# Four layers on one core: seven experts' and layer 3's second projections as seven block products

## The diff under test

The second projections of experts 0 to 6 and of all eight stages of layer 3 become seven block products (a to g) with sums on VectorE, parts copied by ScalarE, and weight sums by GpSimd. The last expert and layer 2 keep the plain product. Groups 2 and 3 of the slot numbers move into the second projections of experts 0 and 1, with VectorE's and GpSimd's work for them. GpSimd's sums for layer 3 start after the first input of layer 2's feed-forward.

```diff
+            def pool_second_sums(g, Q, n, u):
+            b11, b12, b21, b22 = second_blocks(Q, u)
+            t1, t2, t4 = Q.extra2[u]
+            nc.gpsimd.tensor_tensor(t1, b12, b11, ALU.subtract).then_inc(done.sem, 1)
+            after(g, done, 8 * n + 5)
+            nc.gpsimd.tensor_tensor(b12, b22, b12, ALU.subtract).then_inc(done.sem, 1)
+            nc.gpsimd.tensor_tensor(t2, b22, t1, ALU.subtract).then_inc(done.sem, 1)
+            after(g, done, 8 * n + 7)
+            nc.gpsimd.tensor_tensor(t4, b21, t2, ALU.subtract).then_inc(done.sem, 1)
...
 # pe_ff
+            def second(t, u, late_group):
...
+                def part(bank, h, at, w, first=True):
+                    for k in range(4):
+                        ins = nc.tensor.matmul(bank[:, 0:P], h[:, k, at:at + P], w[:, k, :], start=first and k == 0,
+                                               stop=k == 3, skip_group_check=True)
+                    ins.then_inc(done, 1)
+                bank_a, bank_c, bank_d = ([ps[:, 0:512], ps[:, 512:1024]] for ps in (psS, psP, psO))
+                low, high = Q.hid[:, 0:4, :], Q.hid[:, 4:8, :]
+                for m in range(2):
...
+                    part(bank_a[m], low, P * m, b11)
...
+                for m in range(2):
+                    part(bank_c[m], high, P * m, b21)
+                after(pe, Q.s["f_sum"], 8 * (t if Q.kind == "moe" else 0) + 8)
+                after(pe, *Q.summed(t, "s1", 1))
+                for m in range(2):
+                    part(bank_d[m], s1, P * m, t1)
+                after(pe, *Q.summed(t, "s2", 0))
+                for m in range(2):
+                    after(pe, *Q.part(t, "q1", m))
+                    part(bank_a[m], s2, P * m, t2, False)
+                after(pe, *Q.summed(t, "s3", 0))
+                for m in range(2):
+                    after(pe, *Q.part(t, "q2", m))
+                    part(bank_a[m], low, 256 + P * m, t3, False)
+                if late_group:
+                    after(pe, *Q.summed(t, "y11", 1))
+                    pe_slot_sums(pe, late_group)
+                after(pe, *Q.summed(t, "s4", 0))
+                for m in range(2):
+                    after(pe, *Q.part(t, "q3", m))
+                    part(bank_a[m], high, 256 + P * m, t4, False)
+                    after(pe, *Q.summed(t, "y22", m))
+                    part(bank_d[m], s4, P * m, b22, False)
...
             def step(t, u, ahead):
-                late_slots = Q.kind == "moe" and t == 0
-                if late_slots:
-                    pe.wait_ge(rt["slots"], 3)
+                late_group = t + 2 if Q.kind == "moe" and t < 2 else 0
                 hidden(t, u, ahead)
-                if late_slots:
-                    pe_slot_sums(pe, 3)
...
-                result(t, u)
+                if t < Q.seconds:
+                    second(t, u, late_group)
+                else:
+                    result(t, u)
+                if late_group:
+                    pe_slot_turn(pe, late_group)
 
             turn(0, 0)
             turn(0, 1)
-            if Q.kind == "moe":
-                pe_slot_sums(pe, 2)
-                pe_slot_turn(pe, 2)
...
 # dve_ff
+            def second_sums(t):
...
+                nc.vector.tensor_tensor(s1[:, 2:4, :], a21[:, 2:4, :], a22[:, 2:4, :], ALU.add).then_inc(done, 1)
+                after(v, *Q.summed(t, "s1", 1))
+                nc.vector.tensor_tensor(s2, s1, a11, ALU.subtract).then_inc(done, 1)
+                nc.vector.tensor_tensor(a21, a11, a21, ALU.subtract).then_inc(done, 1)
+                after(v, *Q.summed(t, "s2", 0))
+                nc.vector.tensor_tensor(s4, a12, s2, ALU.subtract).then_inc(done, 1)
...
+            def second(t, u, ahead):
+                if Q.kind == "moe":
+                    after(v, *Q.part(t, "h12", 1))
+                second_sums(t)
+                if ahead and Q.kind == "l3":
+                    block(t, "y11", 0)
+                    block(t, "y11", 1)
+                    modulate(t + 1, 1)
+                    block(t, "y22", 0)
+                    block(t, "y22", 1)
+                    mix_input()
+                else:
+                    if ahead:
+                        mix_input()
+                    block(t, "y11", 0)
+                    block(t, "y11", 1)
+                    block(t, "y22", 0)
+                    block(t, "y22", 1)
+                block(t, "y12", 0)
+                block(t, "y12", 1)
+                finish(t, u)
...
             def hidden_two(t, ahead):
-                late = Q.kind == "moe" and t == 0
-                if late:
-                    dve_hot_b(3)
+                if Q.kind == "moe" and t < 2:
+                    dve_hot_a(2 + t)
+                    dve_hot_b(2 + t)
...
-            else:
-                dve_hot_a(2)
-                dve_hot_b(2)
-                dve_hot_a(3)
             norm(0, 0)
             modulate(0)
...
 # act_ff
+            def second(t):
...
+                for name, product, r, lo in (("q1", "b", 0, 0), ("q2", "d", 0, P), ("q3", "e", 2, P), ("y21", "g", 2, 0)):
+                    for m in range(2):
+                        after(a, *Q.product(t, product, m))
+                        nc.scalar.activation(Q.y[:, r + m, lo:lo + P], psS[:, 512 * m:512 * m + P], ACT.Copy
+                                             ).then_inc(s["f_part"].sem, 1)
...
 # pool_moe
                 pool_weight_sums(g, Q, n, n % 2)
+                if n < Q.seconds:
+                    pool_second_sums(g, Q, n, n % 2)
...
             pool_hot(g, 1)
-            pool_hot(g, 2)
             gather(1)
-            pool_hot(g, 3)
+            after(g, Q.s["f_h"], 1)
             for t in range(NG):
+                if t < 2:
+                    pool_hot(g, 2 + t)
...
 # gpsimd, between layers 2 and 3
             following(g, "l2")
+            after(g, Q["l2"].s["f_h"], 1)
             g.wait_ge(ld["l3"], 80)
             pool_weight_sums(g, Q["l3"], 0, 0)
+            pool_second_sums(g, Q["l3"], 0, 0)
```

More of the change, by code:

```diff
@@ L1296, in __init__ @@
                     extra = [[spare.take(512) for _ in range(3)] for _ in range(2)]
+                    self.extra2 = [[spare.take(4, P) for _ in range(3)] for _ in range(2)]
+                    self.mix2 = [spare.take(4, 256) for _ in range(2)]
+                    self.mix2.append(r2[:, 8192:9216].rearrange("p (a b) -> p a b", b=256))
                 elif kind == "l2":
@@ L1306, in __init__ @@
                     extra = [[spare.take(F) for _ in range(3)]] * 2
+                    self.extra2 = [[spare.take(4, P) for _ in range(3)]] * 2
+                    self.mix2 = [spare.take(4, 256) for _ in range(3)]
+                    self.y = spare.take(4, D)
                 if kind == "l3":
@@ L1314, in __init__ @@
                 self.M = 4 if kind == "l3" else 2
-                self.s = signals("f_xn f_a f_h f_y f_done" + {"moe": "", "l2": " f_yt f_bk", "l3": ""}[kind], NG)
+                self.s = signals("f_xn f_a f_h f_done" + {"moe": "", "l2": " f_yt f_bk", "l3": ""}[kind], NG)
                 if kind == "l3":
@@ L1327, in __init__ @@
                                   ).split()
[L1328 to L1331, removed]
+                self.s |= signals("f_y", {"moe": 1, "l2": NG, "l3": 0}[kind])
+                self.seconds = 0
+                if kind != "l2":
+                    self.seconds = NG - 1 if kind == "moe" else NG
+                    self.products += "b0 b1 a0 a1 c0 c1 d0 d1 e0 e1 g0 f0 g1 f1".split()
+                    if kind == "l3":
+                        self.sums.insert(self.sums.index("c12_3"), "s1_0")
+                    else:
+                        self.sums.append("s1_0")
+                    self.sums += "s1_1 s2_0 s3_0 s4_0 y11_0 y11_1 y22_0 y22_1 y12_0 y12_1".split()
+                    self.parts += "q1_0 q1_1 q2_0 q2_1 q3_0 q3_1 y21_0 y21_1".split()
+                absent = (NG - self.seconds) if kind != "l2" else 0
+                self.s |= signals("f_product", NG * len(self.products) - absent * 14)
+                self.s |= signals("f_summed", NG * len(self.sums) - absent * 11)
+                self.s |= signals("f_part", NG * len(self.parts) - absent * 8)
+                self.s |= signals("f_sum", {"moe": 4 * E8 + 4 * (E8 - 1), "l2": 4, "l3": 8}[kind])
                 if kind == "moe":
@@ L1379, in pool_weight_sums, with second_blocks @@
             nc.gpsimd.tensor_tensor(s3, a11, a21, ALU.subtract).then_inc(done.sem, 1)
-            after(g, done, 4 * n + 1)
+            after(g, done, 8 * n + 1)
             nc.gpsimd.tensor_tensor(a21, a21, a22, ALU.add).then_inc(done.sem, 1)
-            after(g, done, 4 * n + 2)
+            after(g, done, 8 * n + 2)
             nc.gpsimd.tensor_tensor(s2, a21, a11, ALU.subtract).then_inc(done.sem, 1)
-            after(g, done, 4 * n + 3)
+            after(g, done, 8 * n + 3)
             nc.gpsimd.tensor_tensor(s4, a12, s2, ALU.subtract).then_inc(done.sem, 1)
```

(139 more changed lines are left out.)

## The program it belongs to

```python
# layer 1: 8 experts, each takes its 512 best rows of 4096
gate = softmax(tok @ Wgate.T); vals, idx = top_k(gate.T, 512)
g = _ln(tok[idx_flat], mlp_g, mlp_b).reshape(512, 8, 256)
y = gelu_tanh(einsum('ked,ehd->keh', g, fc1s) + b1s)     # hidden: 1024
y = (einsum('keh,edh->ked', y, fc2s) + b2s) * w[..., None]
tok = tok.at[idx_flat].add(y.reshape(-1, 256))
# layer 2
x = x + g_mlp * (gelu(modulate(layernorm(x)) @ W1 + b1) @ W2 + b2)
# layer 3
nx = ada_rmsnorm(x)
x = x + (gelu(nx @ w_gate) * (nx @ w_up)) @ w_down
```

## Baseline

| | |
|---|---|
| time, median of 3 runs | 2720.74 us (2714.67 to 2722.98) |
| profiled execution | 2719.1 us, span 2716.9 us |
| mean granted TensorE clock | 0.961 of full speed |
| TensorE matmuls busy | 2491.5 us (92%) |
| VectorE busy | 1742.9 us (64%) |
| ScalarE busy | 1191.5 us (44%) |
| GpSimd busy | 495.9 us (18%) |

### One profiled run, no edit

The page is one execution under the profiler, slowest core; times in us unless marked ns, Lnnn a source line. Parts: engine busy times, 40 slices in busy tenths (PEclk is TensorE's granted clock), DMA queues, the critical chain, the costliest instruction groups (busy, mean ns, idle before and its releaser), DMA issues.

```text
span 2716.9 us, 63322 instructions
## 1 busy us (share of the span) xinstructions
PE 2491.5 (92%) x25441; PEld 1941.4 (71%) x25441; DVE 1742.9 (64%) x3876; ACT 1191.5 (44%) x2456; POOL 495.9 (18%) x472
## 2 busy tenths in 40 slices
PE   6998799999999847997999999996999699879999
PEld 5876466666666636886888888885666587668888
DVE  5888778888887675553554555445555498955554
ACT  5886455555555502341333323332333477623322
POOL 1333001001001115553110111011000265500000
PEclk9999899999999958998999999997999899989999
DMA  6000000000000042454000000000000133200000
GB/s 214 3 3 2 20 23 31 23 23 31 23 23 31 13 134 84 116 138 131 12 0 0 0 0 0 0 1 1 1 1 0 40 111 111 94 8 8 16 16 16
DMA packets 72144, 102.21 MB, mean 38 GB/s; under 512 B 10864, under 2 KB 50288, under 8 KB 71472
## 3 DMA queue, kind: packets, MB, share of 16 engines
q1 hardware_dynamic: 65840, 91.46, 10.5%
q0 software_dynamic: 6144, 8.56, 1.7%
HBM read 67.20 MB, written 32.80 MB: 37 GB/s over the span
## 4 chain that ended last, share of the span: by engine, by line
PE 79%; DMA 7%; DVE 6%; issue 2%; ACT 2%; POOL 2%; SPq 1%; DVEq 0%; POOLq 0%; ACTq 0%
PE psW L322 17%; PE psW L315 9%; PE psP L1405 8%; PE psS L1540 8%; DMA rotated<-work 6%; PE psP L437 4%; PE psP L430 4%; PE psS L1532 4%; PE psO L1405 4%; PE psW L529 3%; PE psS L381 3%; PE psO L414 3%; PE psO L346 2%; PE psP L397 2%; PE psW L1405 2%
## 5 line engine op out<-in xcount | busy, mean ns | idle before, releaser
L322 PE MATMUL psW<-r,work 128*128 128x512 f32 x1024 | 481.7, 604 | 1.0 <-DVE work L773 1.0
L1270 POOL TENSOR_TENSOR work<-work 128x512 f32<-128x512 f32 x128 | 132.0, 1042 | 1135.4 <-DVE work L807 1135.3
L322 PEld LDWEIGHTS psW<-r,work 128*128 128x128 f32 x1024 | 181.0, 191 | 162.1 <-issue 156.5
L315 PE MATMUL psW<-work,r 128*128 128x128 f32 x2048 | 243.5, 278 | 1.0 <-DVE work L773 1.0
L315 PEld LDWEIGHTS psW<-work,r 128*128 128x128 f32 x2048 | 234.8, 193 | 3.5 <-DVE work L773 1.4
L1540 PE MATMUL psS<-r,work 128*128 128x256 f32 x992 | 216.8, 380 | 0.4 <-ACT slots L2311 0.4
L1405 PE MATMUL psP<-work,r 128*128 128x256 f32 x768 | 191.8, 387 | 17.2 <-DVE work L1615 16.5
L1540 PEld LDWEIGHTS psS<-r,work 128*128 128x128 f32 x992 | 188.5, 191 | 25.2 <-ACT slots L2311 0.5
L1184 ACT ACTIVATE work<-work 128x512 f32<-128x512 f32 x128 | 80.1, 626 | 276.5 <-DVE work L786 276.5
L1785 ACT ACTIVATE work<-psP 128x512 f32<-128x512 f32 x64 | 38.2, 597 | 362.5 <-PE psP L1405 362.5
L1405 PEld LDWEIGHTS psP<-work,r 128*128 128x128 f32 x768 | 148.2, 194 | 41.7 <-issue 10.6
(11 more groups left out here) (309 smaller groups left out, 5070.4 us busy)
## 6 DMA issues: line engine op xcount, KB each, us to landing
r<-in_l_fc SPq DMA_DIRECT2D x16, 1024.0 KB, 6.6
rotated<-work SPq DMA_DIRECT2D x60, 256.0 KB
work<-mod_rows SPq DMA_DIRECT2D x64, 128.0 KB, 2.8
work<-rotated SPq DMA_DIRECT2D x30, 256.0 KB
r<-in_l_w SPq DMA_DIRECT2D x2, 3072.0 KB, 14.5
x<-in_x SPq DMA_DIRECT2D x8, 512.0 KB, 9.8
gather_table<-work SPq DMA_DIRECT2D x32, 128.0 KB, 1.8
moe_sum<-work SPq DMA_DIRECT2D x32, 128.0 KB, 1.7
```

Source lines behind the costliest of these rows:

```text
L315: ins = nc.tensor.matmul(ps[:, q * P:(q + 1) * P], w[:, k, lo + q * P:lo + (q + 1) * P], L.hT[:, k, :], start=(k == 0), stop=(k == KC - 1))
L322: ins = nc.tensor.matmul(ps[:, 0:width], L.hT[:, k, :], w[:, k, lo:lo + width], start=(k == 0), stop=(k == KC - 1))
L1270: nc.gpsimd.tensor_tensor(E, E, halves(L.rs)[i].unsqueeze(2).broadcast_to([P, 8, N]), ALU.mult).then_inc(L.s[f"prob{i}"].sem, 1)
```

## Timing with the edit

Slower: a run takes 0.77% more time than it did.

The changed kernel takes 2742.69 us (median of 5 runs, 2736.81 to 2744.08) against 2718.53 us of the kernel before (5 runs, 2714.67 to 2722.98): ratio 1.0077, 95% interval 1.0059 to 1.0094. It is slower by 0.8%, and outside the range that was given.

The account below looks back on a forecast made before the run. TensorE was taken to bound both changed feed-forwards. Terms -17 + 4 + 14 - 6 + 3 - 2 + 1 gave -3 us at about 115 ns, -10 us near 109 ns; leaning there, 2712 us, range 2690 to 2736.

Parts of the forecast that it names:

- The pace of the products: Second projections in 15 stages: 112 instructions of 128 columns at 109 to 119 ns, 12.2 to 13.3 us instead of 13.81.
- The forecast saving of 17 us: TensorE time saved by the second projections over 15 stages, 0.5 to 1.6 us each, from a range of 8 to 24 us.
- 0.5 us of waiting per stage: Layer 3: products wait for VectorE's added sums, allowed at 0.5 us per stage, 4 us in all.
- The waits among the experts: Second projections of seven experts: f waits behind sums stretched by GpSimd, 1 to 3.5 us each, say 2, 14 us together.
- The start of the experts: TensorE's 7.16 us wait for the first input shrinks without GpSimd beside its sum; about 6 us saved.
- The 3 us that the moved slot numbers were to give back: Slot numbers moved into stages 0 and 1 of the experts give back 3 us, an estimate.
- Layer 2: Start of layer 2: gains about 2 us, an estimate.
- The sentence on the slower side: Strongest way to slower: GpSimd stretches every sum of seven experts, 3.5 us waiting each, products at 119 ns; about 2735 us.

## Afterwards

### Why the prediction was wrong

Forecast were 2712 us and a slight gain; measured were 2742.69 us, a ratio of 1.0077 (1.0059 to 1.0094) to the kernel before. The main cause: GpSimd's new weight sums run beside VectorE's sums and stretch them, so that in the stages of experts 2 to 5 the block product f on TensorE waits 4.1 to 5.1 us (in that of expert 1 the slot numbers, which stand ahead of f there, wait 3.4 us for the y blocks, VectorE's sums that finish blocks of the output), and behind the wait TensorE goes on at half its clock. With those GpSimd sums made small for experts 2 to 6 (almost no data, the same instructions and waits) the kernel took 2714.16 us, 28.5 us less and 0.9972 of the kernel before; with the experts' second projections plain and the rest of the change kept, 2704.40 us, 0.9927 of it.

The same kernels divide the 40.4 us that the stages of experts 0 to 6 lost together. With the sums made small these stages lost 10.25 us, and with plain projections 3.13 us. So 30.15 us go with the data of the second weight sums, 3.13 us are the moved slot numbers alone (3.05 us of it in the stages of experts 0 and 1), and 7.12 us come from the block products without that data: 4.12 us in expert 1's stage and 3.25 us in expert 5's, while the rest nearly cancels.

Point by point:

- **The pace of the products** was forecast at 109 to 119 ns for an instruction of 128 columns. Measured were 112 ns (sixteen in 1.79 us), so 112 of them take 12.5 us where the plain projection took 13.81. (The forecast saving of 17 us was put down to 115 ns; it is that of 113 ns.) In layer 3, where 0.5 us of waiting per stage had been allowed, 0.6 us is waited, 0.41 us of it for one VectorE sum, and a second projection takes 13.16 us, 0.65 us less. Layer 3's feed-forward is shorter by 4.94 us. This step held.
- **The waits among the experts** were put at 1 to 3.5 us, 2 us as the likely value, against a saving of 1.1 us (17 us over 15 stages). This is the step that failed. Expert 3's second projection takes 20.82 us instead of 13.81. Its first 88 instructions would take 9.8 us at 112 ns but take 15.54, so 5.7 us are waits, 4.11 of them for f; the last 24 take 5.28 us where 2.7 would do. 5.7 + 2.6 less the 1.3 us that the pace saves makes the 7.0 us that the second projection lost. The mechanism had been named, and also that f stands behind the four sums of the next input. Two things were wrong. The stretching was mis-sized: with eight GpSimd sums, three of those four sums fall beside one, at 1.37 to 1.49 us instead of 0.42, behind three sums of 1024 elements that take 2.2 to 2.3 us instead of 1.22. And the clock was left out, a term put at nothing: the granted clock in the stretch behind the wait was 0.50.
- **That GpSimd is the cause**, and not VectorE's longer queue, is shown twice. Expert 6, whose successor needs no second sums, has the same VectorE queue, waits 0.37 us and takes 27.16 us where experts 2 to 5 take 33.75 to 34.73. With the sums made small, expert 3's stage took 27.27 us with a wait of 0.38 us. The same run shows that the clock follows the wait: without it the products behind f run at 112 ns. It also shows that GpSimd's sums for the first projection can do the same: in expert 5's stage they began 2.16 us after the first block product instead of 0.26 to 0.57, stretched VectorE's sum s4 to 2.28 us and an input sum to 1.49, and f waited 2.13 us.
- **The order on VectorE has its part.** With the y blocks moved ahead of the next input's sums, GpSimd unchanged, f did not wait, and the kernel took 2726.92 us (ratio 1.0024). The rest went to the next input: gathered rows came late behind GpSimd's eight sums, and TensorE waited 3.70 us in one stage and 5.35 us in another.
- **Moving GpSimd's sums behind the scatter** helped only in part (2733.66 us, the wait of f 2.10 us): they then ended just before the other four began, and all eight still lay on the second projection.
- **The start of the experts** was forecast at 6 us less; it is 9.36 us less. The wait for the first input fell from 7.16 to 3.47 us, and a group of slot numbers left the path. The 3 us that the moved slot numbers were to give back came out as 3.05 us where the experts' projections are plain. With the block products they cost more: in expert 1's stage GpSimd's work for the slot numbers and its first weight sum stretched the first half of VectorE's sum s1 to 2.54 us instead of 0.69, and product c waited 1.96 us for s1.
- **Layer 2** was to gain 2 us. The wait of its first transposes fell from 13.56 to 5.94 us, because GpSimd's sums for layer 3 no longer run beside VectorE there: four small VectorE operations that took 1.57 to 2.38 us beside them take 0.18 to 0.19 us now. Of that, 2.67 us were lost again within the feed-forward, which now runs beside them: four VectorE operations that normalise the second input took 6.65 us instead of 1.75. Timelines of TensorE, before and then after:

```profile
1884.47 1.94 PE L1397 MATMUL psW<-consts,work 128*128 128x128 f32 x8 [13.56 <-DVE work L757]
```

```profile
1910.93 1.94 PE L1432 MATMUL psW<-consts,work 128*128 128x128 f32 x8 [5.94 <-DVE work L757]
```

- **The sentence on the slower side** named this mechanism, with 3.5 us per expert and 2735 us. (The terms written for it add up to about 2737 us, just past the range that was given.) The sign and the place were right, the size too small, for want of the clock; it should have had the larger weight, since the trace of before already showed VectorE's sums at two to three times their length.

The Trainium skill, page "SBUF — State Buffer", section "Who interferes with whom", says that a VectorE instruction with two SBUF inputs contends with a GpSimd instruction that reads SBUF. The same page of the Trainium skill, section "SBUF: two separate sides", says that whichever of the two starts first holds the shared port pair for the whole instruction while the other is blocked. The trace agrees: sums of two SBUF tiles grow from 0.42 to 1.4 us and from 1.22 to 2.2 us beside GpSimd's sums, while the modulation, which reads PSUM and column constants, takes 1.65 us for its pair beside GpSimd in the trace of after, as in that of before. A pair of long sums takes 2.2 us, 0.3 us less than the two take one after the other (1.22 and 1.27).

What stays open: even without the second sums' data the experts did not gain. Stages 2 to 4 and 6 took 27.0 to 27.3 us against 26.78 with plain projections. The four GpSimd sums for the first projection still stretch s2 and s3 to 2.2 and 2.3 us there; that this is all of it is not shown. What decides whether the clock falls behind a wait of about 2 us stays open too.

### What to carry to other kernels

A block multiplication trades TensorE time for sums of SBUF tiles, so first price those sums as they run at that place: if GpSimd adds SBUF tiles there too, count every sum of VectorE together with one of GpSimd, as measured for the pair (2.2 us here). On a saturated TensorE a wait costs more than its length, since the clock may fall behind it; here 4.1 us of waiting at f cost 6.7 us. Put the sums that the current stage waits for ahead of those for the next stage, and look at what else GpSimd issues behind its own work.

### What the runs showed of the hardware

- VectorE and GpSimd took turns instruction by instruction over sums of SBUF tiles. VectorE's 1024-element sum went from 1.22 to 2.2 us and GpSimd's 512-element sum from 1.27 to 2.1 us, so a pair took about 2.2 us. A GpSimd sum of only 4 elements still took 1.19 us beside a long VectorE sum, and 0.26 us when it had less to wait for. Instructions on one SBUF tile were held up too: four of VectorE's that normalise rows took 6.65 us beside GpSimd's sums in layer 2, and 1.75 us without them.
- After a wait of 4.1 us on a TensorE that had been near full use the granted clock was 0.50 for the next 5.28 us, 220 ns for an instruction of 128 columns instead of 112; behind the waits of 0.4 us in layer 3 the second projection stayed at 112 ns. A wait of 2.1 us went either way: in the kernel with GpSimd's second sums behind the scatter it came in five stages, and up to the end of the second projection the granted clock was 0.61 to 0.64 in three of them and 1.00 in two. Clocks of 0.50 and 1.00 are the lower and the full level of the two (1.2 and 2.4 GHz).
